# Score matmuls in groups of four head pairs on four row quarters and four banks, the output bias and the normed rows on GpSimd, sums ahead of values

## What was changed

The scores of four pairs are issued together, in rounds over the four quarters of 32 rows, and each pair has a bank of its own (`S0`, `S1`, `M0`, `M1`). The maxima's scores use the same four banks in turn. The matmuls of the sums come ahead of those of the values. The bias matmuls of the output projection go away; GpSimd adds the bias to `x` once a chunk is normed, and GpSimd writes the normed rows (layer 1's last chunk is left to VectorE). The logits of the routing are taken from the row's scale alone, since the other factor is folded away. Outside the parts shown, the loop of GpSimd over the chunks is unrolled, and the last chunk's statistics are taken in two halves.

```diff
+        quad = [S0, S1, M0, M1]
...
+            def scale_rows(c, mean, scale, ready):
+
+
+                for t in range(CHUNK_TILES):
+                    ins = pool.tensor_scalar(normed[:, ds(c * 4 + t, 1), 0:DIM].rearrange("p a d -> p (a d)"),
+                                             x[:, ds(c * 4 + t, 1), :].rearrange("p a d -> p (a d)"),
+                                             mean[:, t:t + 1], scale[:, t:t + 1], ALU.add, ALU.mult)
+                ins.then_inc(ready, 1)
...
+                pool.wait_ge(scale_ready, c * 2 + 2)
+                scale_rows(c, v[6], row_scale, normed_ready)
+
+            def gate_out_bias(l):
+
+                pool.wait_ge(out_bias_in, 16 * (l + 1))
+                pool.wait_ge(gates_ready, 1)
+                step.did(pool.tensor_scalar(out_bias[:, :], out_bias[:, :], gates[:, 2 * l:2 * l + 1], None, ALU.mult))
+                step.settle()
+
+            def add_out_bias(s, c):
+
+                pool.wait_ge(s["h_ready"], c + 1)
+                rows = x[:, ds(c * 4, 4), :]
+                pool.tensor_tensor(rows, rows, out_bias[:, :].unsqueeze(1).to_broadcast([P, CHUNK_TILES, DIM]),
+                                   ALU.add).then_inc(s["biased"], 1)
...
+                gate_out_bias(l)
+                for c in range(2):
+                    add_out_bias(s, c)
                 row_rstd(s, 3)
-                with pool.Fori(1, CHUNKS - 2) as c:
-                    step.enter(c - 1, 3 + (6 if l == 0 else 1))
+                for c in range(1, CHUNKS - 2):
                     row_rstd(s, c + 3)
+                    add_out_bias(s, c + 1)
                     scales = row_scales if l == 0 else gate_scales
                     scales(c - 1)
-                    step.leave(CHUNKS - 3)
+                add_out_bias(s, CHUNKS - 1)
...
                 if p % 4 == 0:
-                    act.wait_ge(s["pv"], c * 2 + (p // 4 + 1))
-                act.activation(probs[p // 4][:, p % 4, :], score[p % 2][:, :], ACT.Exp, scale=SCALE).then_inc(s["s_exp"], 1)
+                    act.wait_ge(s["pv"], c * 4 + 2 * (p // 4) + 2)
+                act.activation(probs[p // 4][:, p % 4, :], quad[p % 4][:, :], ACT.Exp, scale=SCALE).then_inc(s["s_exp"], 1)
...
             def chunk_step(s, l, step, c, e, ahead, nxt):
-                for p in range(PAIRS):
+                for p in range(4):
                     exp(s, c, p)
-                    if p == 3 and ahead:
-                        normalize(s, c * 4 + 8, c + 2)
-                    if p == 5 and ahead:
-                        evac_hT(s, c + 2)
-                    if p == 5:
-                        inverse(s, step, c, 0)
+                if ahead:
+                    normalize(s, c * 4 + 8, c + 2)
+                inverse(s, step, c, 0)
+                if ahead:
+                    evac_hT(s, c + 2)
+                for p in range(4, PAIRS):
+                    exp(s, c, p)
                 if ahead:
                     evac_q(s, l, c + 2, e, 0)
...
+                dve.wait_ge(s["biased"], c + 1)
...
                 if ahead:
                     row_stats_of(s, c * 4 + 8, c + 2, step)
-                for p in range(0, PAIRS, 2):
+                if before and nxt:
+                    queries_low(s, l, c + 1, 1 - e, 1)
+                if before:
+                    add_to_x(s, c - 1, 0)
+                for j in range(8):
                     if nxt:
-                        row_max(s, c + 1, p)
-                        row_max(s, c + 1, p + 1)
-                    if p == 0 and before:
-                        for g in range(2):
-                            add_to_x(s, c - 1, g)
-                    if p == 2 and before:
-                        route_stats_of(c - 1) if s is S[0] else gate_stats_of(c - 1)
-                    if p == 4:
-                        divide(s, c, 0)
-                if before and nxt:
-                    route_logits_of(c - 1) if s is S[0] else gate_rows_of(c - 1)
+                        row_max(s, c + 1, j)
+                    if j == 3 and before:
+                        add_to_x(s, c - 1, 1)
+                divide(s, c, 0)
+                if before:
+                    route_stats_of(c - 1) if s is S[0] else gate_stats_of(c - 1)
+                    if s is S[0]:
+                        route_logits_of(c - 1)
                 if ahead:
                     queries_low(s, l, c + 2, e, 0)
                 divide(s, c, 1)
-                if before and not nxt:
-                    route_logits_of(c - 1) if s is S[0] else gate_rows_of(c - 1)
-                if ahead:
-                    queries_low(s, l, c + 2, e, 1)
...
-                dve.wait_ge(scale_ready, c * 2 + 2)
-                for t in range(CHUNK_TILES):
-                    step.did(dve.tensor_scalar(normed[:, ds(c * 4 + t, 1), 0:DIM].rearrange("p a d -> p (a d)"),
-                                               x[:, ds(c * 4 + t, 1), :].rearrange("p a d -> p (a d)"),
-                                               route_mv[:, t, 0:1], row_scale[:, t:t + 1], ALU.subtract, ALU.mult))
+                dve.wait_ge(route_stats_ready, c + 1)
...
-
-                step.did(dve.tensor_tensor(raw_dot[:, :], raw_dot[:, :], row_scale[:, :], ALU.mult))
-                step.settle()
-                dve.tensor_tensor(logit[:, ds(c * 4, 4)], raw_dot[:, :], row_norm[:, ds(c * 4, 4)], ALU.mult).then_inc(logit_ready, 1)
+                dve.wait_ge(scale_ready, c * 2 + 1)
+                dve.tensor_tensor(logit[:, ds(c * 4, 4)], raw_dot[:, :], route_var[:, 1, :], ALU.mult).then_inc(logit_ready, 1)
...
                 t, m = j // 2, j % 2
                 pe.wait_ge(s["q16_ready"], n * 2 + (m + 1))
-                if j >= 2:
-                    pe.wait_ge(s["max_done"], n * 8 + (j - 1))
+                if j >= 4:
+                    pe.wait_ge(s["max_done"], n * 8 + (j - 3))
+                elif n:
+                    pe.wait_ge(s["s_exp"], n * 8 - 8 + (j + 1) + FIRST)
                 masked = l == 0 and first and t == 0
-                mm = pe.matmul(mid[j % 2][:, :], q16[:, m, t * P:(t + 1) * P],
+                mm = pe.matmul(quad[j % 4][:, :], q16[:, m, t * P:(t + 1) * P],
                                k16[:, ds(b, 1), m, :, :].rearrange("p a h k -> p (a h k)"), start=True, stop=not masked)
                 if masked:
-                    mm = pe.matmul(mid[j % 2][:, :], ident16[:, :], causal_rows16[:, :], start=False, stop=True)
+                    mm = pe.matmul(quad[j % 4][:, :], ident16[:, :], causal_rows16[:, :], start=False, stop=True)
                 mm.then_inc(s["max_ps"], 1)
 
...
-            def scores(s, l, c, e, b, p):
-
-                m = p // 4
-                if p == 0:
+            def scores(s, l, c, e, b, m, nxt):
+
+                if m == 0:
                     pe.wait_ge(s["maxT_sb"], c + 1)
-                if p % 4 == 0:
-                    pe.wait_ge(s["q_low"], c * 2 + (m + 1))
-                if not (isinstance(c, int) and c == 0 and p == 0):
-                    pe.wait_ge(s["s_exp"], c * 8 + p + FIRST)
+                    if c:
+                        pe.wait_ge(s["s_exp"], c * 8 + FIRST)
+                elif nxt:
+                    pe.wait_ge(s["max_done"], (c + 1) * 8 + 8)
+                else:
+                    pe.wait_ge(s["s_exp"], c * 8 + 4 + FIRST)
+                pe.wait_ge(s["q_low"], c * 2 + (m + 1))
                 masked = l == 0 and e == 0
-                quarter = [slice(32 * (q % 4), 32 * (q % 4) + 32) for q in (p, p + 1)]
+                quarter = [slice(32 * i, 32 * i + 32) for i in range(4)]
                 for keys, queries in ((k_pair, qT[e]), (k_pair_low, qT[e]), (k_pair, q_low[e])):
                     for i, rows in enumerate(quarter):
-                        pe.matmul(score[i][:, :], keys[rows, m, b, :, :].rearrange("p r k -> p (r k)"),
+                        pe.matmul(quad[i][:, :], keys[rows, m, b, :, :].rearrange("p r k -> p (r k)"),
                                   queries[rows, m, :], start=(keys is k_pair and queries is qT[e]), stop=False)
                 for i, rows in enumerate(quarter):
-                    mm = pe.matmul(score[i][:, :], neg_sel16[rows, m, :], maxT16[rows, :], start=False, stop=not masked)
+                    mm = pe.matmul(quad[i][:, :], neg_sel16[rows, m, :], maxT16[rows, :], start=False, stop=not masked)
                     if not masked:
                         mm.then_inc(s["s_ps"], 1)
                 if masked:
-                    for i in range(2):
-                        pe.matmul(score[i][:, 0:KEYS], ident16[:, :], causal_keys16[:, :], start=False, stop=True)\
+                    for i in range(4):
+                        pe.matmul(quad[i][:, 0:KEYS], ident16[:, :], causal_keys16[:, :], start=False, stop=True)\
                           .then_inc(s["s_ps"], 1)
 
             def weigh_values(s, c, b, m):
                 if m == 0:
```

(112 more changed lines are left out.)

40 lines of the change are left out of this document (20 added, 20 removed).

## The computation

```
y  = softmax(mask(q k^T / 4)) v                  # q from layernorm(x), k and v from the context
x  = x + tanh(g_xattn) * (y Wo^T + bo)
h  = layernorm(x)
x  = x + tanh(g_ffn) * ffn(h)                    # layer 0: routed light and heavy parts; layer 1: gated top-32 bottleneck
```

## Where the time went without the edit

| | before |
|---|---|
| median of 3 runs | 810.17 us (810.12 to 815.19) |
| the profiled execution: its time, its span | 807.02 us, 805.2 us |
| TensorE busy, of the span | 629.6 us, 78% |
| VectorE busy | 543.8 us, 68% |
| ScalarE busy | 420.8 us, 52% |
| GpSimd busy | 356.8 us, 44% |
| TensorE busy from 75 to 130 us (attention of layer 0) | 53.57 of 55.00 us, granted clock 1.00 |
| VectorE, ScalarE, GpSimd busy there | 44.37, 34.20, 13.18 us |
| TensorE busy from 420 to 480 us (attention of layer 1) | 60.00 of 60.00 us, granted clock 1.00 |
| VectorE, ScalarE, GpSimd busy there | 42.99, 39.13, 15.96 us |

### Profiler output for the unedited kernel

The page is one execution under the profiler, slowest core; times in us unless marked ns, Lnnn a source line. Parts: engine busy times, 40 slices in busy tenths (PEclk is TensorE's granted clock), DMA queues, the critical chain, the costliest instruction groups (busy, mean ns, idle before and its releaser), DMA issues.

```text
span 805.2 us, 12273 instructions
## 1 busy us (share of the span) xinstructions
PE 629.6 (78%) x3279; PEld 360.2 (45%) x3279; DVE 543.8 (68%) x1843; ACT 420.8 (52%) x941; POOL 356.8 (44%) x427
## 2 busy tenths in 40 slices
PE   4699999987675479987789999984957677677672
PEld 3244444444643257866234554432523334343341
DVE  2748888766777873132637767655349999999993
ACT  2556666642344301213556666541687777767762
POOL 2402222212577767765703322122005766766764
PEclk9989999999888779998989999998989999999995
DMA  8600000000000001110000000000000000010101
GB/s 302 247 1 1 1 1 1 1 1 1 1 1 1 0 14 54 52 54 26 14 1 1 1 1 1 1 1 0 0 0 1 0 31 21 0 53 0 52 0 53
DMA packets 15525, 20.04 MB, mean 25 GB/s; under 512 B 2246, under 2 KB 13810, under 8 KB 15222
## 3 DMA queue, kind: packets, MB, share of 16 engines
q1 hardware_dynamic: 11524, 16.14, 5.8%
q0 software_dynamic: 3072, 2.13, 1.0%
q10 hardware_dynamic: 882, 1.20, 0.4%
HBM read 16.28 MB, written 9.45 MB: 32 GB/s over the span
## 4 chain that ended last, share of the span: by engine, by line
PE 46%; issue 17%; POOL 16%; DVE 11%; ACT 5%; DMA 2%; POOLq 1%; ACTq 0%; DVEq 0%; SPq 0%
PE bank L1449 7%; PE bank L1376 6%; POOL arena L495 5%; PE bank L1415 5%; PE bank L1434 4%; PE bank L1437 3%; POOL x L488 3%; POOL arena L502 3%; PE bank L1387 3%; POOL big L450 2%; PE bank L1521 2%; PE bank L1370 2%; PE bank L1509 2%; PE bank L1663 2%; PE bank L1611 2%
## 5 line engine op out<-in xcount | busy, mean ns | idle before, releaser
L1218 DVE MAX8 arena<-arena 128x8 f32<-128x256 f32 x256 | 95.5, 415 | 14.8 <-ACT arena L764 8.6
L1222 DVE MATCH_REPLACE8 arena<-arena 128x256 f32<-128x256 f32 x256 | 102.8, 409 | 0.0
L889 DVE TENSOR_REDUCE max<-bank 128x8 bf16<-128x512 f32 x128 | 81.5, 679 | 17.1 <-PE bank L1387 16.6
L1449 PE MATMUL bank<-kvqo,arena 128*128 128x256 f32 x256 | 68.4, 397 | 6.7 <-DVE arena L899 6.7
L495 POOL TENSOR_TENSOR arena<-arena 128x512 f32<-128x512 f32 x32 | 40.7, 1271 | 68.5 <-ACT arena L784 68.5
L1376 PE MATMUL bank<-arena,kvqo 128*128 128x512 f32 x128 | 60.7, 599 | 1.3 <-ACT arena L592 1.3
L616 ACT ACTIVATE arena<-bank 128x512 f32<-128x512 f32 x64 | 34.7, 595 | 43.4 <-PE bank L1418 32.3
L385 POOL TENSOR_SCALAR var_eps<-mean_var 128x4 f32<-128x4 f32 x16 | 3.7, 231 | 120.0 <-DVE mean_var L880 119.8
L1705 PE MATMUL bank<-gate_all,arena 128*128 128x256 f32 x128 | 43.7, 472 | 15.1 <-ACT arena L777 15.1
L429 POOL TENSOR_SCALAR arena<-big,logit 128x1024 bf16<-128x1024 f32 x16 | 45.2, 2842 | 22.1 <-PE bank L1531 12.7
L1449 PEld LDWEIGHTS bank<-kvqo,arena 128*128 128x128 f32 x256 | 44.5, 194 | 21.6 <-issue 14.2
(11 more groups left out here) (246 smaller groups left out, 1588.6 us busy)
## 6 DMA issues: line engine op xcount, KB each, us to landing
out<-x SPq DMA_DIRECT2D x4, 1024.0 KB, 4.4
x<-in_x SPq DMA_DIRECT2D x1, 3072.0 KB, 20.3
heavy_w<-in_heavy_w SPq DMA_DIRECT2D x1, 2048.0 KB, 11.5
arena<-rows_in SPq DMA_DIRECT2D x4, 257.0 KB, 2.8
x<-in_x SPq DMA_DIRECT2D x2, 512.0 KB, 8.3
kvqo<-in_kvqo SPq DMA_DIRECT2D x2, 512.0 KB, 9.3
kvqo<-in_kvqo SPq DMA_DIRECT2D x1, 1024.0 KB, 13.4
rows_out<-arena SPq DMA_DIRECT2D x4, 256.0 KB, 2.2
```

Of the source, the lines that this page charges most:

```text
L889: dve.tensor_reduce(max16[:, t, :, 2 * m:2 * m + 2], mid[j % 2][:, :].rearrange("p (i r k) -> p i r k", i=4, r=2), AX_X, ALU.max).then_inc ...
L1218: dve.max(top8[:, r, br, :], cols).then_inc(top_step, 1)
L1222: dve.match_replace(cols, top8[:, r, br, :], cols, FOUND).then_inc(top_step, 1)
L1449: pe.matmul(out, yT[:, m, t * P:(t + 1) * P], Wo[l][:, m, :], start=(i == 0 and m == 0), stop=False, skip_group_check=True)
```

## On the chip

Faster: a run takes 4.8% less time than it did.

The changed kernel takes 774.32 us (median of 4 runs, 771.11 to 775.61), and the kernel before 812.48 us in the same comparison. The ratio is 0.9523, with a 95% interval of 0.9473 to 0.9574. The time forecast was 780 us, between 760 and 806.

The account below looks back on a forecast made before the run. The prediction took TensorE to bound both attention stages. Savings of 42 us over 16 steps, less 13 us of new waits, plus 3 us at layer 0's end gave 32 us at best, about 30: 780 us, between 760 and 806.

Parts of the forecast that it names:

- the main term: Attention score groups: four row quarters stream at once, four pairs cost what two did, saving 2.2 us a step.
- lower figure of 1.8 us a step: Score groups: saving if issue limits the larger group, at 0.083 us a matmul and 1.3 us a group.
- The new waits: Attention steps: scores and maxima share four banks, leaving TensorE idle in places; 0.8 us a step, 13 us in all.
- The term of the bias matmuls: Output projection: four bias matmuls of 0.11 us leave each step, saving 0.4 us a step.
- GpSimd has room for its new work: Attention stages: GpSimd can take its added work; no cost was given.
- VectorE loses the normed rows: Attention stages: VectorE is relieved of writing the normed rows; no size was given.
- The end of layer 0's attention: Layer 0, end of attention: loses perhaps 3 us of waiting.
- The sum: Whole kernel: 42 - 13 + 3 = 32 us less at best, about 30 us with some issue limit.

## Looking back

### Why the prediction was right

The prediction named 780 us, and the kernel takes 774.3 us. The direction and the mechanism of the main term held; two smaller terms did not, and the total owes something to luck.

**The main cause is that four score streams run side by side on the four quarters of TensorE's rows.** The prediction said that a group of four pairs would cost what a group of two costs, 1.1 us, and save 2.2 us in each of 16 steps. The four pairs take 0.91 + 0.23 = 1.14 us, where two took 0.90 + 0.23 us. Kept apart as two groups of two by a small matmul over all 128 rows, with the rest of the change in place (in layer 0's masked steps the mask's matmuls part them), the kernel takes 808.15 us, against 809.61 us for the kernel before in that comparison; with the same small matmul where it parts nothing it takes 771.55 us. The difference, 36.6 us over 32 groups, is 1.14 us a group on the average; a plain step of layer 1, with two groups, lost 19.49 - 17.22 = 2.27 us. So this alone is worth nearly the whole gain, and the rest of the change nets 809.61 - 808.15 = 1.5 us. What counts is that nothing over all rows stands between the pairs, and not that their rounds take turns: when the program gave two pairs all their rounds before the other two, all four still started together in the steps without a mask, and the kernel took 778.69 us. The prediction's lower figure of 1.8 us a step, in case TensorE could not issue 16 matmuls faster than 0.083 us each, was not needed: a round of four takes 0.23 us, as a round of two did. The Trainium skill, TensorEngine Tiling (Array Packing), "Key Properties", states that tiles in different places of the array can load weights and multiply in parallel; the trace agrees, with 16 matmuls in 1.14 us.

**The new waits were sized about right for layer 1 and too dear for half of layer 0's steps.** The prediction charged 0.8 us a step for four banks shared between scores and maxima. In layer 1 a step went from 19.2 to 17.2 us, 2.0 us, where two score groups and four bias matmuls on TensorE come to 2.26 + 0.44 = 2.7 us; 0.7 us a step was given back. The chain of waits shows where: VectorE's maxima and its second addition stand between the two score groups, and TensorE, busy for all of the 19.19 us of such a step before, is busy for 16.74 of 17.22 us. In layer 0's steps without a mask VectorE is not in the chain, and they gained 2.4 to 2.5 us.

**The term of the bias matmuls was mis-sized.** The prediction took 0.44 us a step, 7 us in all, off the path. With matmuls of zeros put back in their place, the kernel became 3.4 us slower. In layer 0's steps without a mask the charge was right: each became 0.44 us longer, and all four matmuls stand in the chain. In layer 1 a step became only 0.23 us longer: two of the four delay nothing there, since VectorE, which takes the result, comes late to the second half anyway. The prediction had read the chain of the kernel before, in which TensorE was everything; in the new order VectorE stands in it in layer 1. The 3.4 us are a net figure: beside these steps, one in which TensorE's mean granted clock rose from 0.79 to 0.85 became 1.5 us shorter, and one in which it fell from 1.00 to 0.91 became 1.7 us longer.

**"GpSimd has room for its new work" was wrong in place.** It was true of the stretch and false of the start. GpSimd was busy for 10.08 of 17.22 us in a step of layer 1, but at a layer's start its new work (0.93 us for the gated bias, 4.64 us for two additions) stood ahead of the row scales that TensorE's transposes waited for. Layer 1's first step went from 24.3 to 28.9 us. With the scales computed first, this step took 22.5 us, layer 0's first step 22.2 instead of 24.5 us, and the kernel 766.16 us, 8.2 us less. In layer 0 it was VectorE that the additions held up: beside them a conversion of 4x256 elements took 2.32 us, and 0.28 us once they came later. The place of the bias on GpSimd thus cost more than the 3.4 us that it saved on TensorE.

**"VectorE loses the normed rows" had no price, and has one.** With these rows back on VectorE in the new order, the kernel took 783.08 us, 8.8 us more. Before, every piece of the chain in a plain step was TensorE's; the prediction said so of both attention stages, and it does not hold for the ten microseconds from 76 to 86 us in layer 0, where ScalarE, VectorE and GpSimd stand in it. In the new order VectorE's way from one step's end to the next step's maxima is part of it in layer 1, where four of six middle steps last 18.0 to 18.7 instead of 17.2 us. Not all of the 8.8 us is VectorE's work: in layer 0 TensorE's clock was granted at 0.50 for some 3 us, which made one step 1.5 us longer, and why it fell there was not tested. Without this part of the change, the kernel would thus have lost about a quarter of what the score groups are worth.

**The end of layer 0's attention** was forecast to become 3 us shorter. From the start of the last step to the start of the routing it became 5.6 us shorter (34.5 to 28.9 us). How much of that is the last step's own score groups and how much the earlier logits was not measured apart.

**That the total fits so well is in part luck.** The sum expected 32 us less, and the two profiled executions differ by 33.4 us. Against 1.8 us for each of 16 steps and 3 us for the end of layer 0, the twelve middle steps together gained 3.8 us more and the last steps 1.6 us more; the two first steps lost 4.6 us where the sum gave them 3.6, and the stretches outside attention gained 4.3 us that the sum does not name. These errors nearly cancel. The medians differ by 38.2 us, 4.8 us more, because the kernel before took 812.48 us in the comparison and 807.02 us in its profiled execution.

### What to carry to other kernels

Matmuls that use a quarter of TensorE's rows are worth bringing together until all quarters are taken, and above all worth freeing from matmuls over all rows that stand between them: with such matmuls between the groups, of 16 columns in most of them, the kernel here took 36.6 us longer. Once the engine that was the whole chain gets faster, price the next one at the place where its work falls, not by its idle share. And when work moves to an engine with time to spare, look for the stage in which that engine is on the chain, and queue the new work behind what others wait for there: the order of one line was worth 8.2 us.

### What the runs showed of the hardware that was not expected

Groups of matmuls on different row quarters ran together without being written together. The program gave two pairs all their four rounds before the next two pairs, and the trace shows all four starting their first round together and 16 matmuls done in 1.16 us, unless a matmul over all rows stood between; then the second group started 1.24 to 1.30 us after the first. The Trainium skill, TensorE: Matmul & The Clock Gate, "The mechanism", says that matmuls start and end in program order; in this trace those of other row quarters started ahead of earlier ones, and the measurement decides.

A small VectorE operation can be held up by a large one on GpSimd. A conversion of 4 x 256 elements took 2.32 us while GpSimd added the bias to 128 x 1024 elements, and 0.28 us in the run in which that addition came later. The Trainium skill, SBUF — State Buffer, "Who interferes with whom", says that a copy or cast of VectorE in one of its two-port modes and a GpSimd instruction exclude each other for a whole instruction; the 2.32 us agree with it.
